# First two row tiles multiplied with each quarter of the weight while it is prepared, the low-rank matrices behind W_b_rank folded into one, small loads first

### What is the reference?

```python
xn = layernorm(x)                                   # x: 8 x 4096 x 2048
s  = butterfly(xn @ W_b_rank @ W_b_state, A) @ W_c_rank @ W_c_model + D_vec * xn
w_scale = max|weight| per row / 127                 # weight: 2048 x 2048
x_scale = max|xn| per row / 127
acc = round(xn / x_scale) @ round(weight / w_scale).T
y = acc * x_scale * w_scale + bias
out = x + s * silu(y)
```

### What was edited?

R = 2 row tiles are taken through the large product in eight units of 512 output channels, unit(r, g), each as soon as the four weight tiles of quarter g are in wT. wT is laid out by quarters, and the staging buffers lie under other buffers. ScalarE alone copies the transposed weight (2048 elements per partition instead of half of them), and the first four row tiles get their moments within the stage. Butterfly, W_c_rank and W_c_model are folded into one 64 x 2048 matrix with a single group of four matmuls, and W_b_rank is loaded as fp16 without a fold; the eight interleaved groups that folded the small matrix into W_b_rank are gone. The weight loads are issued once W_b_state and W_c_rank have landed, and the first loads of u after some weight loads. ScalarE makes the normalized rows from u instead of from the scaled copy, with two more small GpSimd operations per row tile. After the stage, z3, ffn, z2 and ffn of 30 row tiles follow in the order of before.

```diff
+R = 2
+SLOT = [0, 1, 2, 3] * 3 + [0, 1, 0, 1]
+UNIT = {(0, 0): 0, (1, 0): 1, (0, 1): 2, (1, 1): 3, (0, 2): 4, (1, 2): 5, (0, 3): 6, (1, 3): 7}
...
+            sync.wait_ge(w_ld[1], 16)
             uload(0)
+            sync.wait_ge(w_ld[3], 16)
             uload(1)
             transpose(0)
+            sync.wait_ge(w_ld[0], 32)
+            uload(2)
             transpose(1)
-            uload(2)
             uload(3)
-            for c in range(C):
-                if c + 4 < C:
-                    if c == 0:
-                        sync.wait_ge(p_wt, NT)
-                    if c == 1:
-                        sync.wait_ge(a_wq, NT)
-                    uload(c + 4)
-                if c + 2 < C:
-                    transpose(c + 2)
+            transpose(2)
+            sync.wait_ge(a_pre, 6)
...
-            scalar.dma_start(out=wbrS[:], in_=wbr_h.rearrange("(t p) n -> p t n", p=128)
-                             ).then_inc(wbr_ld, 16)
+            scalar.dma_start(out=ub[4][0:64, :], in_=wcm_h).then_inc(wcm_ld, 16)
...
             def quant(oc):
                 scalar.wait_ge(d_ws, 3 * oc + 3)
-                if oc >= 2:
-                    scalar.wait_ge(p_wt, oc - 1)
-                scalar.activation(out=wq[:, oc % 2, :], in_=stg[oc % NS][:], func=ACT.Identity,
+                if oc >= 3:
+                    scalar.wait_ge(p_wt, oc - 2)
+                scalar.activation(out=wq[oc % 3][:], in_=stg[SLOT[oc]][:], func=ACT.Identity,
             def wevict(oc):
                 scalar.wait_ge(p_wt, oc + 1)
-                scalar.activation(out=wT[:, 8:16, oc * 128:(oc + 1) * 128],
-                                  in_=tps[:, oc % 2, 8:16, :],
+                k = oc % 4
+                scalar.activation(out=wT[:, oc // 4, :, k * 128:(k + 1) * 128],
+                                  in_=tps[:, oc % 2, :, :],
                                   func=ACT.Identity).then_inc(a_we, 1)
...
-            evict(5, wsm[:], ffnps[0:64, 512:576])
-            scalar.wait_ge(d_cst, 7)
-            for oc in range(NT):
-                if oc == 1:
-                    moments(0)
-                if oc == 5:
-                    moments(1)
-                quant(oc)
...
+            evict(5, wsmT[:], ffnps[0:64, 512:640])
+            quant(0)
+            moments(0)
+            quant(1)
+            wevict(0)
+            quant(2)
+            evict(6, wcm16[:], ffnps[:])
+            wevict(1)
+            quant(3)
+            moments(1)
+            wevict(2)
+            quant(4)
+            wevict(3)
+            quant(5)
+            z2evict(0)
+            moments(2)
...
+            wevict(10)
+            quant(12)
+            moments(3)
+            wevict(11)
+            quant(13)
+            wevict(12)
+            quant(14)
+            wevict(13)
+            quant(15)
+            wevict(14)
+            wevict(15)
+            scalar.wait_ge(a_wq, NT)
             xnorm(0)
-            for c in range(C):
+            zevict(0)
+            silu(0)
+            xnorm(1)
+            zevict(1)
+            xnorm(2)
+            for c in range(R, C):
...
-            def wevict(oc):
-                vector.wait_ge(p_wt, oc + 1)
-                vector.tensor_copy(out=wT[:, 0:8, oc * 128:(oc + 1) * 128],
-                                   in_=tps[:, oc % 2, 0:8, :]).then_inc(d_we, 1)
...
+
+            def yunit(r, g):
+                yevict(r, UNIT[r, g] + 1, UNIT[r, g] % 3, g * 512, 512)
...
+            wscale(0)
+            wscale(1)
+            wback(0)
+            wscale(2)
+            rowmax(0)
...
+            wscale(6)
+            wback(5)
+            wscale(7)
+            wback(6)
+            yunit(0, 0)
+            rnd(1)
+            rowmax(2)
...
+            wback(12)
+            wscale(14)
+            wback(13)
+            yunit(0, 2)
+            wscale(15)
+            wback(14)
+            yunit(1, 2)
+            wback(15)
+            rowmax(3)
+            scaled(3)
+            yunit(0, 3)
+            ssum(0)
+            yunit(1, 3)
...
             tensor.wait_ge(a_pre, 4)
-            tensor.matmul(ffnps[0:64, 512:576], wbsT[:, 0, :], wcrS[:, 0, :],
-                          start=True, stop=False)
-            tensor.matmul(ffnps[0:64, 512:576], wbsT[:, 1, :], wcrS[:, 1, :],
-                          start=False, stop=True).then_inc(p_pre, 1)
+            for h in range(2):
+                col = 512 + 64 * h
+                tensor.matmul(ffnps[0:64, col:col + 64], wcrS[:, 0, :], wbsT[:, 0, :],
...
+            def unit(r, g):
+                k = UNIT[r, g]
+                tensor.wait_ge(d_rnd, r + 1)
+                tensor.wait_ge(a_we, 4 * g + 4)
+                if k >= 3:
+                    tensor.wait_ge(d_y, k - 2)
+                for t in range(NT):
+                    mm = tensor.matmul(ffnps[:, (k % 3) * 512:(k % 3 + 1) * 512], xT[:, r, t, :],
+                                       wT[:, g, t, :], start=(t == 0), stop=(t == NT - 1))
+                    if t == NT - 1:
+                        mm.then_inc(p_ffn, 1)
...
-            for oc in range(8):
-                wtile(oc)
...
-                    if oc == 0:
-                        tensor.wait_ge(wbr_ld, 16)
-                        tensor.wait_ge(a_pre, 5)
-                    for t in range(4):
-                        mm = tensor.transpose(ffnps[0:64, t * 128:(t + 1) * 128],
-                                              wbrS[:, 4 * r + t, :], ident[:])
...
-                            mm.then_inc(p_pre, 1)
-                else:
-                    tensor.wait_ge(a_pre, 6 + 2 * r)
...
-                            mm.then_inc(p_pre, 1)
+            tensor.wait_ge(a_pre, 5)
+            tensor.wait_ge(wcm_ld, 16)
+            for og in range(4):
+                mm = tensor.matmul(ffnps[:, og * 512:(og + 1) * 512], wsmT[:],
+                                   ub[4][0:64, og * 512:(og + 1) * 512], start=True, stop=True)
+                if og == 3:
+                    mm.then_inc(p_pre, 1)
+            wtile(0)
+            wtile(1)
+            wtile(2)
+            wtile(3)
+            z2(0, 0)
+            wtile(4)
+            unit(0, 0)
+            z2(1, 0)
+            wtile(5)
+            unit(1, 0)
+            wtile(6)
+            wtile(7)
             wtile(8)
-            tensor.wait_ge(d_we, 8)
-            tensor.wait_ge(a_we, 8)
-            ffn(0, 0)
-            for oc in range(9, NT):
-                wtile(oc)
-            tensor.wait_ge(wcm_ld, 32)
-            tensor.wait_ge(d_we, NT)
-            tensor.wait_ge(a_we, NT)
-            z3(0)
-            z2(1)
-            ffn(0, 1)
-            for c in range(1, C):
-                z3(c)
+            unit(0, 1)
+            wtile(9)
+            unit(1, 1)
+            z2(2, 0)
+            wtile(10)
+            wtile(11)
+            wtile(12)
+            unit(0, 2)
+            wtile(13)
+            unit(1, 2)
+            wtile(14)
+            wtile(15)
+            unit(0, 3)
+            tensor.wait_ge(a_wq, NT)
+            z3(0, 2)
+            unit(1, 3)
+            z3(1, 2)
+            for c in range(R, C):
+                z3(c, c)
...
+            gpsimd.wait_ge(sm_ld, 32)
+            wload(0)
+            wload(1)
+            gpsimd.dma_start(out=wbr16[:], in_=wbr_h.rearrange("(t p) n -> p t n", p=128)
+                             ).then_inc(wbr_ld, 16)
             wload(2)
...
+            power(0)
+            wload(4)
+            wload(5)
+            power(1)
+            wload(6)
+            wload(7)
+            wload(8)
+            power(2)
+            wload(9)
...
```

More of the change, by code:

```diff
@@ L18, with half, ydone @@
 M16 = 1536.0
+R = 2
 NU = 6
-NX = 3
+NX = 4
+NY = 3
+NZ = 4
 SR = 8
-NS = 4
-NM, VS, QM, PW, RP, XS, A2 = 0, 1, 2, 3, 5, 7, 8
+NM, VS, QM, PW, RP, XS, A2, RS, NB = 0, 1, 2, 3, 5, 7, 8, 9, 10
+SLOT = [0, 1, 2, 3] * 3 + [0, 1, 0, 1]
+NTH = [SLOT[:i].count(SLOT[i]) for i in range(NT)]
+PREV = [max([j for j in range(i) if SLOT[j] == SLOT[i]], default=-1) for i in range(NT)]
+UNIT = {(0, 0): 0, (1, 0): 1, (0, 1): 2, (1, 1): 3, (0, 2): 4, (1, 2): 5, (0, 3): 6, (1, 3): 7}
+LAST = [max(UNIT[r, g] for g in range(4)) + 1 for r in range(R)]
 def ring(i, n):
     return 16 * (i // n + 1)
+def half(c, h):
+    return 4 * R + 2 * (c - R) + h + 1
+def ydone(c):
+    return LAST[c] if c < R else half(c, 1)
 def build():
@@ L51, in build @@
         pes = ExitStack()
-        stg = [pes.enter_context(nc.sbuf_tensor(f"stg{i}", [128, D], F32)) for i in range(NS)]
-        wq = pes.enter_context(nc.sbuf_tensor("wq", [128, 2, D], F16))
+        psb = lambda n, s, dt=F32: pes.enter_context(nc.sbuf_tensor(n, s, dt))
+        stg0 = psb("stg0", [128, D])
+        stg1 = psb("stg1", [128, D])
+        wq0 = psb("wq0", [128, D], F16)
+        wq1 = psb("wq1", [128, D], F16)
+        psb("gap", [128, 6 * D])
+        stg2 = psb("stg2", [128, D])
+        stg3 = psb("stg3", [128, D])
         pes.close()
```

(220 more changed lines are left out.)

74 lines of the change are left out of this document (24 added, 50 removed).

### What did one profiled run look like?

One profiled execution on the slowest core, in us unless ns is written; L12 is line 12 of the kernel. 1 busy time (PEld: TensorE's weight loads), 2 busy tenths in 40 slices (PEclk: granted clock), 3 DMA queues, 4 the chain that ended last, 5 costly groups with the idle time before them and its releaser, 6 DMA issues.

```text
span 622.2 us, 8623 instructions; the slowest of 8 cores (619.2 to 622.2 us)
## 1 busy us (share of the span) xinstructions
PE 539.9 (87%) x3008; PEld 263.6 (42%) x3008; DVE 489.3 (79%) x534; ACT 376.7 (61%) x334; POOL 63.1 (10%) x89
## 2 busy tenths in 40 slices
PE   0327384599999999999999999999999999999990
PEld 0126353444444444444444444444444444444440
DVE  0677887678888888888888888888888888888653
ACT  0277667766666666666666666666666666666321
POOL 3011110001111111111111111111111111101000
PEclk9985567699999999999999999999999999999996
DMA  8838596146556565556556565555555555533411
GB/s 233 249 135 166 190 282 241 68 89 172 174 173 172 170 170 170 169 170 170 170 169 171 170 183 173 175 176 173 177 174 173 177 172 176 170 101 103 102 67 69
DMA packets 80764, 102.41 MB, mean 165 GB/s; under 512 B 70290, under 2 KB 70354, under 8 KB 70482
## 3 DMA queue, kind: packets, MB, share of 16 engines
q1 hardware_dynamic: 71168, 50.34, 32.7%
q0 software_dynamic: 7136, 50.87, 22.6%
q10 hardware_dynamic: 2418, 0.66, 0.5%
HBM read 52.05 MB, written 33.55 MB: 138 GB/s over the span
## 4 chain that ended last, share of the span: by engine, by line
PE 83%; DVE 8%; DMA 3%; issue 3%; ACT 2%; DVEq 0%; ACTq 0%; POOLq 0%
PE ffnps L506 72%; PE zps L495 4%; DVE wstat L318 4%; PE zps L484 3%; DMA wcrS<-Wcr 3%; PE tps L472 2%; DVE stats L340 1%; DVE wq L329 1%; DVE wT L335 1%; PE ffnps L527 1%; DVE ub L397 0%; ACT zs L235 0%; ACT wq L195 0%; ACT wT L200 0%; DVE wbsB L309 0%
## 5 line engine op out<-in xcount | busy, mean ns | idle before, releaser
L506 PE MATMUL ffnps<-wT,xT 128*128 128x512 f16 x2048 | 456.4, 381 | 0.0
L506 PEld LDWEIGHTS ffnps<-wT,xT 128*128 128x128 f16 x2048 | 199.1, 98 | 239.6 <-issue 5.1
L235 ACT ACTIVATE zs<-zps,stats 128x1024 f16<-128x1024 f32 x64 | 67.8, 1111 | 165.8 <-PE zps L495 165.8
L376 DVE SCALAR_TENSOR_TENSOR y<-ffnps,stats,brep 128x1024 f16<-128x1024 f32 x64 | 82.0, 1281 | 21.3 <-PE ffnps L506 21.2
L340 DVE TENSOR_REDUCE stats<-q 128x1 f32<-128x2048 f32 x32 | 72.9, 2277 | 8.9 <-ACT q L213 8.9
L397 DVE TENSOR_TENSOR ub<-zs,ub 128x2048 f32<-128x2048 f16 x32 | 73.4, 2293 | 3.7 <-DVE zs L394 0.5
L241 ACT ACTIVATE y<-y 128x2048 f16<-128x2048 f16 x32 | 61.1, 1908 | 11.7 <-DVE y L376 11.7
L213 ACT ACTIVATE q<-ub,stats 128x2048 f32<-128x2048 f32 x32 | 64.2, 2005 | 3.0
L220 ACT ACTIVATE xn<-v,stats 128x2048 f16<-128x2048 f16 x32 | 63.6, 1987 | 0.0
L210 ACT ACTIVATE q<-ub 128x2048 f32<-128x2048 f32 x32 | 61.1, 1909 | 0.1
L472 PE MATMUL tps<-ident,wq 128*128 128x128 f16 x256 | 28.1, 298 | 36.9 <-DVE wq L329 36.7
(11 more groups left out here) (64 smaller groups left out, 204.2 us busy)
## 6 DMA issues: line engine op xcount, KB each, us to landing
ub<-u SPq DMA_DIRECT2D x32, 1024.0 KB, 7.1
out<-ub POOLq DMA_DIRECT2D x32, 1024.0 KB, 4.2
stg<-Wff POOLq DMA_DIRECT2D x16, 1024.0 KB, 10.5
wbrS<-Wbr ACTq DMA_DIRECT2D x1, 512.0 KB, 26.8
wcm<-Wcm POOLq DMA_DIRECT2D x2, 256.0 KB, 17.9
xT<-v SPq DMA_TRANSPOSE x32, 4.5
wbsA<-Wbs ACTq DMA_DIRECT2D x1, 64.0 KB, 11.8
wcrS<-Wcr ACTq DMA_DIRECT2D x1, 64.0 KB, 18.1
```

The costliest lines, as they stand in the source:

```text
L235: scalar.activation(out=zs[:, c % 2, h * 1024:(h + 1) * 1024], in_=zps[:, h * 1024:(h + 1) * 1024], func=ACT.Identity, scale=st(c, XS)).th ...
L376: vector.scalar_tensor_tensor(out=y16[:, c % 2, h * 1024:(h + 1) * 1024], in0=ffnps[:, h * 1024:(h + 1) * 1024], scalar=st(c, XS), in1=bre ...
L506: mm = tensor.matmul(ffnps[:, og * 512:(og + 1) * 512], xT[:, c % NX, t, :], wT[:, t, og * 512:(og + 1) * 512], start=(t == 0), stop=(t == ...
```

### What were the times without the change?

| | before |
|---|---|
| time, median of 3 runs | 622.8 us (621.92 to 623.04) |
| the profiled execution: its own time | 623.77 us |
| the profiled execution: span of its slowest core | 622.2 us (cores: 619.2 to 622.2) |
| TensorE busy | 539.9 us, 87% of the span |
| VectorE busy | 489.3 us, 79% |
| ScalarE busy | 376.7 us, 61% |
| mean granted TensorE clock of the cores | 0.934 to 0.956 of full speed |
| read from and written to HBM | 52.05 MB and 33.55 MB |

### What happened to the run time?

The kernel now needs 1.5% more time.

The changed kernel takes 632.27 us (median of 4 runs, 629.36 to 635.44), before 622.92 us (median of 4 runs by now, 621.92 to 623.28): a ratio of 1.0154, 95% interval 1.0098 to 1.0209. By the ratio it is slower by 9.6 us where 606 us was forecast. The profiled execution, the quickest of the four, took 629.36 us, with a span of 627.8 us on its slowest core; its cores span 620.9 to 627.8 us.

A forecast was written before the change was run, and what follows sets the result against it. The row loop was taken as bound by TensorE, the changed weight stage by ScalarE; 622.8 us less 13 of the loop, less 1 to 5 of the stage, gave about 606 us, range 596 to 615.

The forecast's parts named there:

- One row tile leaves the loop, with 2 us more at the handover, 13 us less: Row loop: one row tile, about 15 us, goes; the handover costs some 2 us more; 13 us off the loop.
- With the small loads first the weight stage begins 13 us earlier, near 16 us: Start of the weight stage: VectorE reaches its first weight tile near 16 us instead of 29.33, 13 us earlier.
- ScalarE becomes the bound with some 84 us: Weight stage: with roundings, full copies and moments, ScalarE's work grows from 60.97 to some 84 us and bounds the stage.
- 15 us of idle time on ScalarE, the stage ends near 117 us: Weight stage: ScalarE idles 15 us for transposes behind units and the late load of u; the end is near 117 us.
- The strongest way to the other side: Weight stage: units delay ScalarE some 10 us per quarter, last loads late; ends 15 us later, about 624 us; slower: 0.05.

### Why was the prediction wrong: the stage waits for data in its lists, not for work?

The main cause: the early row tiles tie the weight stage to transfers that come late. The stage ended at 136.6 us where the forecast had 117, because ScalarE was idle for 38.7 us in it instead of 15, waiting for DMA transposes of x and for loads, directly or through the lists of TensorE and VectorE. Without the three DMA transposes of the stage (row tiles 0 to 2 left untransposed) the kernel took 623.32 us, about as before (622.92); with the loads of u and of the weight also issued earlier, 611.57 us in a single execution; the changed kernel 632.27.

Point by point:

- *One row tile leaves the loop, with 2 us more at the handover, 13 us less.* Right: from the end of the stage to the last product it takes 12.7 us less (476.92 against 489.66).
- *With the small loads first the weight stage begins 13 us earlier, near 16 us.* Right: VectorE's first weight tile is at 15.1 us instead of 29.3, 14.2 us earlier; the wait for W_c_rank went from 18.12 to 3.50 us.
- *ScalarE becomes the bound with some 84 us.* Its work was sized rightly (79.9 us from the first rounding on), but it did not bound the stage: it was idle a third of the time.
- *15 us of idle time on ScalarE, the stage ends near 117 us.* This step failed: idle was 38.7 us, and the 23.7 us that it left out are the whole miss at the end of the stage (136.6 against 117), ScalarE's work having come out 4 us lower. The forecast's 15 us were to cover the late load of u and the waits behind the units. The load of u alone took 12.5; the waits for transposed weight and for weight scales, 15.0 + 7.7 = 22.7 us in the stage before, stayed at 13.2 + 10.2 = 23.4 us, though ScalarE had become busier. No term stood for transposes of x, or for loads that wait behind row statistics. In the stage the three transposes landed 7.6 to 22.4 us after issue on the eight cores; the median of all 32 on the slowest core, most of them in the loop, is 4.4 us. Before the change the first was as slow there (7.6 to 16.8 us) at no cost, since row tile 0 was wanted only at 84 us. Now z2(0), z2(1) and z2(2) wait for them in the midst of TensorE's list, and the transposes of the weight behind them wait too, then ScalarE, then the slots and the next weight loads. The stage ended 30 to 32 us after the third transpose had landed, on seven cores of eight. With the transposes left out and the loads issued earlier, the stage ended at 113 to 119 us with 20.6 us idle on the slowest core, close to the forecast.
- *The strongest way to the other side: units at half clock hold ScalarE up, and the last weight loads come late.* The side was right and the main mechanism wrong. With six units moved out of the stage it still ended 30 to 32 us after the third transpose had landed (at 121 to 140 us), and the kernel took 651.2 us. The late last loads were there but small: the last was issued at 120.37 us, when a rounding had freed its slot, and ScalarE waited 3.00 us for that tile's scale.

The shares: loads alone (first load of u at the start, GpSimd's list reordered) bring the ratio from 1.0154 to 1.0022, about 8 us; leaving out the transposes alone to 0.9998, about 10 us; all together, from 632.27 to 611.57, about 21 us, that last by a single execution. By itself the early load of u brought 2.5 us, not clear of the noise, and the reordered list none: the first left the third transpose to land 16 to 27 us after issue (13 to 22 without the edit), the second the first transpose after 11 to 23 us (8 to 10). The kernel's time is also that of the slowest of eight cores, and the waits made these differ: the cores' spans within one execution differ by 1.8 to 5.1 us before, 6.9 to 13.1 after, and 19 to 21 with GpSimd's list alone reordered.

Why a transpose is slow beside loads is only argued. Per row tile a transpose counts 2080 packets for 0.53 MB (from the packets and megabytes of the DMA queue with and without three of them), some 250 bytes each. GpSimd's queue, which carries the weight tiles, moved 14.46 MB in 2463 packets in the stage, some 5900 bytes each. Weight tiles of 1 MB were issued three at a time just ahead: 3 from 79.84 us, and a transpose at 83.93 that took 21.08. The Trainium skill, page "DMA: Bandwidth & Descriptors", section "Queues, rings and completion order", says that a DMA engine takes turns between its queues packet by packet. By that rule, and if the profile's packets are the rule's, many small packets would wait behind as many large ones; the slow landings agree (21.08 us against 4.4), but no run here shows the turns themselves. Why one core's transpose takes 13 us and another's 25 in the same kernel stays open.

### What carries over to other kernels?

Work moved into a stage that loads data is not priced by the engines' idle time there: it brings its own transfers, which run beside that stage's loads, and each wait for them stands in an in-order list ahead of the stage's own work. Idle time that a stage already shows stays in the forecast until an edit takes its cause away; a busier engine did not wait less here (22.7 us before, 23.4 after, in the same two waits). Look up how long the new inputs take to land in that stage (here 8 to 22 us, against 4.4 in the loop), and whether the list can go on without them. Taking one late transfer away shows little while another ends just after it; take them away together before judging.

### What did the runs show of the hardware that was not expected?

A DMA transpose of one row tile landed 4.4 us after issue at the median, most of them beside the loop's steady traffic, and up to 27.4 us after issue beside weight loads. TensorE's mean granted clock in the stage, on the slowest core, was 0.64 before, 0.84 with the six units in it, and 1.00 with them moved out; the stage was no shorter at 1.00 (121.60 us) than at 0.84 (118.58 us). Nor did its end go with the clock among the cores with the units moved: 121.1 us at 0.78 on one, 137.5 at 0.79 on another, 139.6 at 1.00 on a third.
